# A two-layer graph network: edge-list loads, table clears, the first panel load and the last chunk's width are changed

## The diff under test

The edge-list loads on GpSimd's queue wait until ScalarE has split all 8 weight rows of N0; x tile 1 is loaded behind four weight rows instead of two. The clears of adj_in and adj_out, four transfers of 1.6 MB each, are issued one per node tile in tiles 0 to 7 instead of four before tile 0's store and four in tile 2. The edge work on VectorE and its check on TensorE move one or two tiles later, and the first split of x moves from ScalarE to VectorE. The panel load of mean0's first chunk is issued behind the load for step 21, which waits for step 17, instead of behind step 23's; the next chunk's two panels wait until the first has landed. In self_turned, mean0 and gather the last chunk's matmuls stream 226 columns instead of 256, and self_turned's operands for it are loaded by two transfers, high and low apart.

```diff
+        def node_cols(chunk):
+            return min(chunk[1] * T, N - chunk[0] * T)
...
             load_x(0)
-            load_w(N0, 0)
-            load_w(N0, 1)
+            for k in range(4):
+                load_w(N0, k)
             load_x(1)
-            load_w(N0, 2)
-            load_w(N0, 3)
...
-                sp.dma_start(xs_flat[:, i % 4 * 2 * BANK:i % 4 * 2 * BANK + n * 2 * T].bitcast(F32).rearrange("p (n j) -> p n j", n=n),
-                             xt_scr[t0:t0 + n, :, k, :].rearrange("t p j -> p t j")).then_inc(xk_full[i % 4], 16)
-            load_chunk_1(0)
+                slot = xs_flat[:, i % 4 * 2 * BANK:i % 4 * 2 * BANK + n * 2 * T].bitcast(F32)
+                if c < 2:
+                    sp.dma_start(slot.rearrange("p (n j) -> p n j", n=n), xt_scr[t0:t0 + n, :, k, :].rearrange("t p j -> p t j")
+                                 ).then_inc(xk_full[i % 4], 16)
+                else:
+                    for h in range(2):
+                        sp.dma_start(by_tile(slot[:, h * n * T:(h + 1) * n * T]), xt_scr[t0:t0 + n, :, k, h * T:(h + 1) * T].rearrange(
+                            "t p j -> p t j")).then_inc(xk_full[i % 4], 16)
+                if i == 21:
+                    load_chunk_1(0)
+            sp.wait_ge(m1_full[0], 16)
             load_chunk_1(1)
...
             pool.wait_ge(edges_pad, 16)
+            pool.wait_ge(w_hi_done, KD)
...
-            turn_hi(0)
             for k in range(KD):
                 split_hi(N0, k)
-            clear(adj_in, cleared_in)
             store_turned(0)
...
-                if t == 2:
-                    clear(adj_out, cleared_out)
+                if t < 4:
+                    clear(adj_in, t, cleared_in)
+                elif t < 8:
+                    clear(adj_out, t - 4, cleared_out)
...
+            dve.wait_ge(xt_turned, 1)
+            nc.vector.tensor_copy(xs[:, 0, :, 0:T], by_tile(pair_bank(2))).then_inc(xt_hi_done, 1)
             turn_lo(0)
...
-                    if t == 0:
+                    if t == 1:
                         edge_keys()
-                    elif t == 1:
+                    elif t == 2:
                         edge_cells()
+                    elif t == 3:
+                        edge_form()
+                        repeats(0)
+                    elif t >= 4:
+                        repeats(t - 3)
                     evict_lo(N0, t)
...
-                    width = CHUNKS0[c][1] * T
+                    n = CHUNKS0[c][1]
+                    width = node_cols(CHUNKS0[c])
...
-                            ins = nc.tensor.matmul(by_tile(ps[:, d, 0:width]), w[:, k, left, d * P:(d + 1) * P],
-                                                   where[:, 0:width // T, right, :],
+                            ins = nc.tensor.matmul(block_of[d], w[:, k, left, d * P:(d + 1) * P], where[right],
...
-                    width = n * T
-                    panels = m1_panels[c]
+                    width = node_cols((t0, n))
+                    panels = m1_panels[c][:, :, :, 0:width // (n // 2)]
```

More of the change, by code:

```diff
@@ L130, in build @@
         zeros = flat(u[:, 8:10, :, :])[:, 0:ZERO_RUN].bitcast(F32)
-        all_keys = flat(u[:, 4:5, :, :])[0:EP, 0:KEY_LOAD]
-        pair_eqs = flat(u[:, 5:6, :, :])[0:EP, 0:EC * PAIR_KEYS]
+        all_keys = flat(u[:, 7:8, :, :])[0:EP, 0:KEY_LOAD]
+        pair_eqs = flat(u[:, 6:7, :, :])[0:EP, 0:EC * PAIR_KEYS]
         def panels_at(region, first, n):
@@ L287, in g_bank, with xk_count @@
             return (0, 1, 2, 3, 6, 7)[m % 6]
+        def node_cols(chunk):
+            return min(chunk[1] * T, N - chunk[0] * T)
+        def xk_count(i):
+            return 16 * (i // 4 + 1 + max(0, i // 4 - 2 * KD // 4 + 1))
         def lines(chunk):
@@ L593, in evict_hi, with clear @@
                 nc.scalar.activation(u[:, t, 0, :], pair_bank(acc_pair(q, t)), ACT.Copy).then_inc(u_hi_done, 1)
-            def clear(table, done):
+            def clear(table, a, done):
                 act.wait_ge(zeros_ready, 1)
                 runs = table.rearrange("(p a j) o -> a p (j o)", a=4, j=ZERO_RUN)
-                for a in range(4):
-                    act.dma_start(runs[a, :, :], zeros).then_inc(done, 16)
+                act.dma_start(runs[a, :, :], zeros).then_inc(done, 16)
             act.wait_ge(eps_ready, 1)
             nc.scalar.activation(scrap_act[:, :], eps[:, :], ACT.Copy)
-            turn_hi(0)
             for k in range(KD):
                 split_hi(N0, k)
-            clear(adj_in, cleared_in)
             store_turned(0)
@@ L895, in _ @@
                     turn_lo(t + 1)
-                    if t == 0:
+                    if t == 1:
                         edge_keys()
-                    elif t == 1:
+                    elif t == 2:
                         edge_cells()
+                    elif t == 3:
[3 more added lines that the diff above has]
+                        repeats(t - 3)
                     evict_lo(N0, t)
                     if t == 1:
-                        edge_form()
-                        repeats(0)
                         dve.wait_ge(b0_turned, 1)
                         nc.vector.tensor_copy(b0c[:, :], ps[:, 7, 0:KD]).then_inc(b0c_ready, 1)
-                    elif t >= 2:
-                        repeats(t - 1)
                 else:
@@ L913, in _ @@
                         split_lo(S0, k)
-            for g in range(NT - 2, GROUPS):
+            for g in range(NT - 4, GROUPS):
                 repeats(g)
@@ L1128, in linear @@
                 steps = sum((high[k] + (low[k - lag] if k >= lag else []) for k in range(KD)), []) + sum(low[KD - lag:], [])
+                if q == N0 and t == 0:
+                    steps[1:3] = steps[2:0:-1]
                 if q == GCN and t == NT - 1:
@@ L1139, in linear @@
                         turn_tile(t + 1)
-                    if q == N0 and t == 1 and i == 16:
+                    if q == N0 and t == 2 and i == 16:
                         pe.wait_ge(bad_ready, 1)
@@ L1157, in self_turned @@
                 for i, (c, k) in enumerate(S0_STEPS):
-                    width = CHUNKS0[c][1] * T
+                    n = CHUNKS0[c][1]
+                    width = node_cols(CHUNKS0[c])
                     first, final = i % KD == 0, i % KD == KD - 1
-                    pe.wait_ge(xk_full[i % 4], 16 * (i // 4 + 1))
-                    where = xs_flat[:, i % 4 * 2 * BANK:(i % 4 + 1) * 2 * BANK].rearrange("p (n h j) -> p n h j", h=2, j=T)
+                    pe.wait_ge(xk_full[i % 4], xk_count(i))
+                    slot = xs_flat[:, i % 4 * 2 * BANK:i % 4 * 2 * BANK + n * 2 * T]
+                    if c < 2:
+                        where = [slot.rearrange("p (n h j) -> p n h j", h=2, j=T)[:, :, h, :] for h in range(2)]
+                        block_of = [by_tile(ps[:, d, 0:width]) for d in range(KD)]
+                    else:
+                        where = [slot[:, h * n * T:h * n * T + width] for h in range(2)]
+                        block_of = [ps[:, d, 0:width] for d in range(KD)]
                     if c == 0:
@@ L1190, in mean0 @@
                     for k in range(NT):
-                        ins = nc.tensor.matmul(ps[:, 6 + c % 2, 0:width].rearrange("p (n j) -> p n j", j=PW), typed(ones_r[0:rows(k), :], exact),
+                        ins = nc.tensor.matmul(ps[:, 6 + c % 2, 0:width].rearrange("p (n j) -> p n j", n=n // 2), typed(ones_r[0:rows(k), :], exact),
                                                typed(panels[0:rows(k), k, :, :], exact), start=(k == 0), stop=(k == NT - 1))
@@ L1201, in mean0 @@
                             for h in range(2):
-                                ins = nc.tensor.matmul(ps[:, h_bank(m), 0:width].rearrange("p (n j) -> p n j", j=PW),
+                                ins = nc.tensor.matmul(ps[:, h_bank(m), 0:width].rearrange("p (n j) -> p n j", n=n // 2),
                                                        typed(u[0:rows(k), k, h, d * P:(d + 1) * P], exact), typed(panels[0:rows(k), k, :, :], exact),
@@ L1228, in gather @@
                 for c, (t0, n) in enumerate(CHUNKS):
-                    width = n * T
+                    width = node_cols((t0, n))
+                    panels = m2_panels[c][:, :, :, 0:width // (n // 2)]
                     pe.wait_ge(m2_full[c], 16 * n // 2)
@@ L1234, in block_step @@
                         for h in range(2):
-                            ins = nc.tensor.matmul(ps[:, g_bank(KD * c + d), 0:width].rearrange("p (n j) -> p n j", j=PW),
-                                                   typed(yd[:, h, d * P:(d + 1) * P], exact), typed(m2_panels[c][0:rows(k), k, :, :], exact),
+                            ins = nc.tensor.matmul(ps[:, g_bank(KD * c + d), 0:width].rearrange("p (n j) -> p n j", n=n // 2),
+                                                   typed(yd[:, h, d * P:(d + 1) * P], exact), typed(panels[0:rows(k), k, :, :], exact),
```

(2 more changed lines are left out.)

## What the kernel has to compute

```python
def sage(h, W_self, W_neigh, b):      # mean over incoming edges
    mean = segment_sum(h[src], dst) / max(deg, 1)
    return h @ W_self + mean @ W_neigh + b
h1 = relu(sage(x, W_self0, W_neigh0, b0))
x1 = layernorm(x + sage(h1, W_self1, W_neigh1, b1))
# graph convolution with self loops: h = x1 @ W.T + b, each edge weighted by deg^-1/2 of both ends, summed over edges
out = layernorm(x1 + gcn(x1, src, dst, W, b))
```

## Where the time went without the edit

| what | us |
|---|---|
| median of 3 runs (lowest, highest) | 903.05 (902.84, 903.63) |
| the profiled execution | 903.53 |
| its span | 901.8 |
| TensorE busy | 869.2 (96%) |
| first matmul of linear(N0) starts at | 9.18 |
| TensorE's mean granted clock, 0 to 20 | 1.00 |
| the same, 20 to 30, 30 to 40, 40 to 50, 50 to 60 | 0.66, 0.83, 1.00, 0.66 |
| the same, 60 to 240 | 1.00 |
| the same, 265.59 to 276 | 0.78 |
| GpSimd issues the edge-list loads (L518) at | 9.74 |
| ScalarE issues adj_in's four clears (L599) from, and for | 27.16, 3.69 |
| ScalarE's wait before it splits x tile 2 (L560), for DMA xt_scr<-xs | 17.20 |
| DMA share, 10 to 20, 20 to 30, 30 to 40, 40 to 50 | 0.94, 0.93, 1.03, 1.00 |

### Its profile

One profiled execution on the slowest core, in us unless ns is written; L12 is line 12 of the kernel. 1 busy time (PEld: TensorE's weight loads), 2 busy tenths in 40 slices (PEclk: granted clock), 3 DMA queues, 4 the chain that ended last, 5 costly groups with the idle time before them and its releaser, 6 DMA issues.

```text
span 901.8 us, 11245 instructions
## 1 busy us (share of the span) xinstructions
PE 869.2 (96%) x4403; PEld 741.0 (82%) x4403; DVE 382.6 (42%) x683; ACT 144.0 (16%) x200; POOL 409.6 (45%) x335
## 2 busy tenths in 40 slices
PE   4889999999979999999999999999999999999996
PEld 3668888888879889988888888888889889988885
DVE  3356667400006866611115222226665534455554
ACT  3111114020212111300013000001111212200000
POOL 4007788877778847877778778500000000000000
PEclk9889999999989999999999999999999999999999
DMA  8949847463595798533366778876458467655551
GB/s 260 360 196 346 281 129 239 114 187 84 156 298 148 207 268 269 160 98 104 113 238 223 253 243 273 256 224 216 161 179 300 153 208 223 234 184 197 197 194 57
DMA packets 109818, 185.56 MB, mean 206 GB/s; under 512 B 16398, under 2 KB 85014, under 8 KB 103616
## 3 DMA queue, kind: packets, MB, share of 16 engines
q1 hardware_dynamic: 58320, 113.56, 39.1%
q10 hardware_dynamic: 40208, 69.37, 21.4%
q0 software_dynamic: 11232, 1.84, 3.6%
HBM read 114.83 MB, written 69.69 MB: 205 GB/s over the span
## 4 chain that ended last, share of the span: by engine, by line
PE 91%; DMA 4%; DVE 2%; ACT 1%; issue 1%; ACTq 1%; DVEq 0%
PE ps L1149 45%; PE ps L1170 11%; PE ps L1202 11%; PE ps L1222 10%; PE ps L1235 10%; DMA xt_scr<-xs 2%; DMA outb<-in_L_gnn_W_neigh 1%; PE ps L1133 1%; PE ps L1093 1%; PE ps L1191 1%; PE ps L1103 1%; ACT outb L638 1%; DVE w L768 1%; DMA xin<-in_x 0%; DVE sacc L1026 0%
## 5 line engine op out<-in xcount | busy, mean ns | idle before, releaser
L1149 PE MATMUL ps<-w,xs 128*128 128x512 f32 x1440 | 340.8, 397 | 13.3 <-ACT xs L560 6.4
L1149 PEld LDWEIGHTS ps<-w,xs 128*128 128x128 f32 x1440 | 273.5, 191 | 72.4 <-ACT xs L560 6.9
L521 POOL DMA_INDIRECT adj_in<-mult,idx_in x160 | 199.6, 1248 | 101.2 <-issue 101.2
L521 POOL DMA_INDIRECT adj_out<-loops,idx_out x160 | 198.7, 1242 | 72.2 <-issue 63.0
L1170 PE MATMUL ps<-xs,w 128*128 128x512 f32 (+1 forms) x576 | 111.0, 354 | 1.0 <-ACT outb L638 1.0
L1170 PEld LDWEIGHTS ps<-xs,w 128*128 128x128 f32 x576 | 95.4, 189 | 16.7 <-ACT outb L638 1.5
L1149 PE MATMUL ps<-u,xs 128*128 128x512 f32 x432 | 98.2, 389 | 0.0
L1202 PE MATMUL ps<-w,u 128*128 128x256 f32 (+3 forms) x640 | 97.0, 313 | 0.0
L1149 PEld LDWEIGHTS ps<-u,xs 128*128 128x128 f32 x432 | 81.0, 188 | 16.8
L1202 PEld LDWEIGHTS ps<-w,u 128*128 128x128 f32 (+1 forms) x640 | 89.0, 193 | 6.6
L1222 PE MATMUL ps<-u,xs 128*128 128x512 f32 (+1 forms) x400 | 91.3, 390 | 0.6 <-DVE outb L991 0.6
(11 more groups left out here) (132 smaller groups left out, 602.1 us busy)
## 6 DMA issues: line engine op xcount, KB each, us to landing
xs<-xt_scr SPq DMA_DIRECT2D x30, 1024.0 KB
xt_scr<-xs ACTq DMA_DIRECT2D x10, 1024.0 KB
xin<-in_x SPq DMA_DIRECT2D x18, 512.0 KB
xs<-xt_scr SPq DMA_DIRECT2D x16, 512.0 KB
adj_in<-u ACTq DMA_DIRECT2D x4, 1600.0 KB, 13.6
adj_out<-u ACTq DMA_DIRECT2D x4, 1600.0 KB
w<-adj_in SPq DMA_DIRECT2D x5, 1280.0 KB, 12.0
xs<-adj_in SPq DMA_DIRECT2D x10, 640.0 KB, 5.3
```

The source lines that it names most:

```text
L521: pool.indirect_dma_start(table, bass.IndirectOffsetOnAxis(ap=index[0:EP, j:j + 1], axis=0), counts[0:EP, j:j + 1], None, bounds_check=CEL ...
L1149: ins = nc.tensor.matmul(acc[:, cols], xs[:, t % 2, k, left * T:(left + 1) * T], w_row(q, k, right)[:, cols], start=(i == 0), stop=(i == l ...
```

## Measured

About level: a run takes 0.48% less time than it did.

The changed kernel takes 897.83 us (median of 15 runs, 895.56 to 902.35) against 902.84 us of the kernel before in the same runs: a ratio of 0.9952, 95% interval 0.9936 to 0.9968. It is faster by half a per cent, 5 us, where 30 were forecast. The profiled execution has a span of 896.1 us, against 901.8 before. A ratio here is not exactly the quotient of the two medians, and all ratios leave out one execution of the kernel before that took 3069.6 us.

The account below looks back on a forecast made before the run. The prediction took TensorE to bound the kernel. Gains of 19 us at the start, 6.5 from the panel and 5 from the columns summed to 30.5 us, so 872.5, predicted as 873 us, between 864 and 885.

Parts of the forecast that it names:

- the start: Up to self_turned's last chunk: 25 us lost to waits and low clock; moving both causes gives back 19 us.
- the panel: Ahead of mean0: panel issued about 5 us earlier and alone; 4.64 us wait and 2 us of low clock go, 6.5 us.
- the columns: Last chunks' 192 + 170 + 160 matmuls: 30 fewer columns save 12 ns each, 6.4 us, taken as 5 us.
- Later edge work and scatters stay off the path: Work moved later costs TensorE no time, because GpSimd has slack before each panel.
- The feared dear narrow product: 226-column matmuls at 0.23 us each would add 55 us over 522, about 933 us; chance of slower 0.11.

## Afterwards

### Why the prediction was wrong

The prediction summed 19 us from the start, 6.5 from the panel and 5 from the columns, and said of everything moved later that it would stay off the path. The kernel gained 5.0 us.

**"Later edge work and scatters stay off the path" is the step that failed, and it is the main cause of the small outcome.** In the kernel before the scatters into the adjacency table began at 66.4 us and the queue that loads mean0's panels never waited for them; in the changed one they begin at 78.1, since the last clear of the table is issued at 68.7, in tile 3, and lands at 77.2. There was slack, as the prediction said, but only about 7 us before the second chunk's panels. By then the scatters were 10.3 us later and TensorE with its load queue 11.0 us earlier: the queue stood 14.2 us and later another 7.5 us for scatters, the fetches behind it came late to VectorE, and TensorE waited 2.7 and 4.8 us for VectorE and ran at a clock of 0.93 and 0.88 in those chunks. The stretch from the start of self_turned's last chunk to the end of mean0 grew by 6.2 us, where the forecast let it shrink by about 10. With only half of the scatters made, that stretch fell from 138.3 to 129.9 us and the kernel from 897.8 to 888.4; with only the fourth clear issued one tile earlier, it fell to 132.3 and the kernel to 891.4. Without the new wait of one panel load for another, the strongest rival, it stayed at 138.7. So 9.5 of the 25 us that were missing hang on the scatters alone, and in that kernel 4.7 us of another wait came back, told below under the panel. The edge work moved later came onto the path too, as the next paragraph tells.

**The start, 19 us expected, measured 11.** The 25 us of loss up to self_turned's last chunk are there in the trace, and the waits of 2.2 and 4.2 us for the split of x, which the prediction laid to tile 0's store behind four clears, are gone with the clears spread over eight tiles. The other half was mis-sized. Holding the edge lists back cut the wait for weight rows from 4.15 to 0.95 us, but VectorE got the lists only at 47.6 us, and TensorE met a new wait of 6.0 us for the check of the edges, with the clock at 0.88 and 0.78 around it. With the hold taken out, the weight wait was 4.25 us again, the new wait gone, and self_turned's last chunk began at 226.8 us, where it began at 227.4 to 230.0 in five kernels with the hold. So that part of the change gained nothing and, if anything, cost 0.6 to 3.2 us, and the 11 us do not rest on it. What is left to bring them are the spread clears, the later load of x tile 1, and the first split of x on VectorE; none was run alone.

**The panel, 6.5 us expected: about 5 measured, for another reason.** The forecast took the 4.64 us ahead of mean0 for the landing of the first panel. But TensorE also branches there, on a flag that says whether edges are repeated. With that branch taken out of the kernel before, and the three panels still loaded together, the wait was zero and the clock stayed at 1.00. It is the time to get through the branch. It was 4.6 to 4.7 us where the DMA engines were 1.0 to 1.2 busy (316 to 337 GB/s in the 2 us windows that the wait fills), and 1.56 us in the changed kernel, where they were at 0.5, because the second panels stood waiting for scatters. That agrees with what the Trainium skill says on the page "Runtime: NRT & Kernel Launch", section "Instruction fetch mechanics": instructions are fetched ahead in sequence by DMA, and a taken branch to a target outside the window must first fetch it. The traces show the wait and its going with the branch; they do not show the fetch itself. The changed kernel won 3.1 us of the wait and 2.0 us of low clock behind it. But the gain was not one to keep: the kernel before without that branch took 903.6 us against 903.9 (ratio 1.0002, 0.9989 to 1.0015), as mean0 ended at the same moment. Its last chunk waited 3.1 us for VectorE, which had stood 8.1 us for the store of one of its results to land.

**The columns, 12 ns a matmul expected, measured 8.** In gather's last chunk of the changed kernel (timeline):

```profile
761.35 2.03 PE L1260 MATMUL ps<-u,w 128*128 128x226 f32 x16
...
779.30 0.51 PE L1282 MATMUL ps<-ones_nt,sacc 128*128 128x1 f32 x4
```

160 matmuls follow each other in 17.95 us, 112.2 ns each; before, with 256 columns, 19.27 us, 120.4 ns. By the slope between 512 and 256 columns, 0.41 ns a column, it should have been 108. Over 522 matmuls that is 4.3 us, close to the 5 taken. The feared dear narrow product, 0.23 us each, did not appear. The page "TensorE: Matmul & The Clock Gate", section "LDWEIGHTS (loading the stationary operand)", of the Trainium skill gives a weight load as its columns divided by 1.2 in ns, which for 128 columns makes 107 ns (an estimate from that page). That is 1 ns below the 108 of the slope; the measured 112.2 ns lie above both, and no run shows what the 4 ns are.

The sum with the measured terms: 11.0 at the start, less 6.2 in the stretch up to linear(N1), plus 1.3 in gather gives 6.1 us, against 5.7 between the spans and 5.0 between the medians.

### What to carry to other kernels

When the pacing engine is made to arrive earlier, write down for every producer it meets when that producer starts and ends, before and after: here the last of four clears, issued in tile 3 instead of ahead of tile 0's store, started a chain of 160 scatters 11.7 us later, and GpSimd works that off at about 1.5 us a scatter. Moving this clear back by one tile took about 6 us off the kernel's time. A load queue works in order, so one load that waits for a late producer holds back all that stand behind it, among them fetches that have nothing to do with it. A wait that the profile puts down to "issue" right behind a branch is worth an experiment without the branch before it is put down to data.

### What the runs showed of the hardware

TensorE's branch ahead of mean0 cost 4.64 and 4.70 us in two kernels whose DMA engines were full in that stretch, 1.56 us in the changed kernel and 1.4 to 2.2 us in three variants of it, where they were 0.4 to 0.6 busy, and nothing visible in the two kernels where the branch was left out. Windows of the changed kernel with only every second scatter made show the stretch and what it does to the clock (stretch; us, then busy us and instructions of PE, PEld, DVE, ACT, POOL; granted clock, DMA share, GB/s):

```profile
248.00:250.00 2.00, 0.00 (x0) 0.00 (x0) 0.00 (x0) 0.47 (x1) 1.48 (x2) 1.00 1.18 337
250.00:252.00 2.00, 0.00 (x0) 0.00 (x0) 0.00 (x0) 0.00 (x0) 1.70 (x2) 0.87 1.02 333
252.00:254.00 2.00, 1.37 (x6) 1.40 (x7) 0.00 (x0) 0.47 (x1) 1.58 (x2) 0.50 1.06 385
254.00:256.00 2.00, 2.00 (x12) 2.00 (x11) 0.75 (x2) 0.66 (x2) 1.50 (x2) 0.50 1.00 295
256.00:258.00 2.00, 2.00 (x11) 2.00 (x11) 1.42 (x1) 0.76 (x2) 1.69 (x2) 0.50 0.56 139
...
260.00:262.00 2.00, 2.00 (x19) 2.00 (x18) 0.69 (x3) 0.42 (x1) 1.52 (x2) 1.00 0.30 66
```

After 4.7 us of standing still the granted clock is at 0.50, the lower level of 1.2 GHz, and the profile counts 11 or 12 matmuls in 2 us, where it counts 19 at full clock. And the edge lists, loaded beside tile stores and a table clear, landed 20.3 us after their issue (the median of two transfers of 547 KB, issued from 21.48 on and used at 47.60).
